# A fused image-and-text transformer layer with experts: embedding and projection stages joined into twelve windows

### Which function is being tuned?

```python
# x: 32 images 3x96x96; x_txt: 32 x 128 atom numbers (0..118); D = 192
p = patches(x)                                   # 36 patches of 16x16x3 an image
p = layernorm(p, ln1_g, ln1_b) @ W_lin + b_lin   # 768 -> 192
p = layernorm(p, ln2_g, ln2_b)
h = concat([cls, p]) + pos                       # 37 image tokens
h = concat([h, atom_table(x_txt)], axis=1)       # 37 + 128 tokens
q, k, v = split(layernorm(h) @ w_qkv)            # 12 heads of 16
o = softmax(q @ k.T * 192**-0.5) @ k             # values are k
h = h + o @ w_out
y = layernorm(h)                                 # the expert of a token: argmax(y @ Ws + bs)
h = h + prob_max * (gelu(y @ W1[e] + b1[e]) @ W2[e] + b2[e])   # 8 experts, 768 wide
```

### What was edited?

- The patch mean is folded into the weights: `wlg` loses its row means and the mean over rows, so that ACT only cuts out a window (`xni`), and DVE scales after the product (`y_out`).
- A window is a tile: 96 rows, one patch column of 16 images, are normalized, placed and projected with no passage through DRAM. One loop of windows on each engine holds patches, norms and projections, a step apart.
- Projected parts are written image by image into `ptm` and `pts` in SBUF. The loop loads moving parts from `ptm` by DMA and uses `pts` and `ptm` as stationary operands where they lie; only values, logits and the row itself go to DRAM (`vimg`).
- The class token joins tile 0 (120 rows) and is copied to every image. Tokens are counted column of patches by column, so token numbers are permuted.
- V and router logits become one product; PSUM banks of the projections are single instead of double. Loads, set-up work and small products change order and engine.

```diff
-PER = 3
-TILES = 1 + -(-B // PER)
+NWIN = 2 * G
+NT0 = NWIN + 1
+PR = B // 2 * G
+NR = NIMG + 1
-            return NAT if t == 0 else min(PER, B - PER * (t - 1)) * NIMG
+            return NAT + 1 if t == 0 else PR
...
 # SP
-                sp.dma_start(st[s][:].rearrange("p w g n -> p (w g n)"), pimg[src][:, 0:3 * HG * NIMG])\
-                    .then_inc(part_in[s], 16)
-                sp.dma_start(mv[s][:, :, NAT:SK],
-                             pimg[src][:, 2 * HG * NIMG:5 * HG * NIMG].rearrange("p (w n) -> p w n", n=NIMG))\
-                    .then_inc(part_in[s], 16)
+                if i == 0:
+                    for done in (tile_k2, tile_q1, tile_ql):
+                        sp.wait_ge(done, 1 + G * (h + 1))
+                    sp.wait_ge(cls_put, h + 1)
...
+                sp.dma_start(mv[s][:, :, NAT:SK], ptm[h][:, i, :, 0:NIMG]).then_inc(part_in[s], 16)
...
+            def window_out(i):
+
+                h, w = divmod(i, G)
+                sp.wait_ge(tile_v, i + 2)
+                sp.dma_start(vimg[h * IH:(h + 1) * IH, G * w:G * w + G, :], vt[w][:]).then_inc(win_out[w], 16)
...
+            for i in range(G):
+                window_out(i)
...
+            for n in range(XS):
+                load(Turn(n))
+            for i in range(G, NWIN):
+                window_out(i)
...
 # POOL
+            def deviations(i):
+
+                parts = (((P - 8, 0, 1), (PR, 1, 2)) if i == 0 else ((PR, 0, 2),) if i < NWIN else ((PR, 0, 1),))
+                pool.wait_ge(tile_mean, i + 1)
+                if i < NWIN:
+                    pool.wait_ge(y_square, i + 1)
+                for n, a, b in parts:
+                    last = pool.tensor_scalar(varp[0:n, i, a:b], mvp[0:n, i, 1 + a:1 + b], EPS, None, ALU.add)
+                last.then_inc(dev_var, 1)
+                pool.wait_ge(dev_var, i + 1)
+                for n, a, b in parts:
+                    last = pool.tensor_tensor(rstdp[0:n, i, a:b], varp[0:n, i, a:b], halfs[0:n, a:b], ALU.pow)
+                last.then_inc(dev_rstd, 1)
...
+            for j in range(NWIN + 3):
+                if j < NWIN:
+                    patch_deviation(j)
+                if 0 <= j - 1 < NT0:
+                    deviations(j - 1)
+                    tile_normal(j - 1)
...
+                if 0 <= j - 2 < NT0:
+                    tile_scale(j - 2)
+                if 0 <= j - 1 < NWIN:
+                    place(j - 1)
+                if 0 <= j - 2 < NT0:
+                    tile_second(j - 2)
...
 # ACT
+            for j in range(NWIN + 4):
+                if 0 <= j - 1 < NWIN:
+                    y_squares(j - 1)
+                if j < NWIN:
+                    patch_turned(j)
...
+                if 0 <= j - 1 < NT0:
+                    tile_round(j - 1)
+                if j + 1 < NWIN:
+                    patch_window(j + 1)
+                if 0 <= j - 2 < NT0:
+                    tile_values(j - 2)
...
+                if 0 <= j - 1 < NT0:
+                    tile_firsts(j - 1)
...
 # DVE
+            last.then_inc(w_step, 1)
+            dve.wait_ge(w_step, 1)
+            dve.tensor_reduce(rowm[:], wlg[:], AX.X, ALU.add).then_inc(w_step, 1)
+            dve.wait_ge(w_step, 2)
+            dve.scalar_tensor_tensor(out=wlg[:], in0=spread(rowm[:].unsqueeze(2), 2, D), scalar=-1.0 / D, in1=wlg[:],
+                                     op0=ALU.mult, op1=ALU.add).then_inc(w_step, 1)
...
+            for j in range(NWIN + 2):
+                if j < 2:
+                    same_atoms(dve, 2 + j)
...
+                if j + 1 < NWIN:
+                    stats_of_patches(j + 1)
+                if 0 <= j - 1 < NWIN:
+                    y_scale(j - 1)
+                if 0 <= j - 1 < NT0:
+                    tile_rest(j - 1)
+                if j < NWIN:
+                    y_out(j)
+                if j < NT0:
+                    tile_moments(j)
+                if 0 <= j - 1 < NT0:
+                    tile_stacks(j - 1)
...
 # PE
+            for j in range(NWIN + 2):
+                if j < NWIN:
+                    patch_transpose(j)
+                if 0 <= j - 1 < NT0:
+                    tile_transpose(j - 1)
+                if j < NWIN:
+                    patch_embed(j)
+                if j in SMALLS:
+                    small_product(4 + SMALLS.index(j))
+                if 0 <= j - 1 < NT0:
+                    tile_project(j - 1)
+            for done in (tile_k1, tile_k2, tile_q1, tile_ql, tile_qm, tile_v):
+                pe.wait_ge(done, NT0)
+            pe.wait_ge(cls_put, 2)
+            pe.wait_ge(late_ready, 6)
             pe.wait_ge(banks_ready, 1)
```

More of the change, by code:

```diff
@@ L262, in build @@
-        IH = B // 2
[L263 to L281, removed]
-        g1 = sbe("g1", [P, 2, C])
-        b1v = sbe("b1v", [P, 2, C])
@@ L284, in build @@
-        bl_all = sbe("bl_all", [P, D])
[L285 to L296, removed]
@@ L310, in build @@
[L310 to L321, removed]
@@ L351, in build, with sba @@
         hot = [sb(f"hot{i}", [NAT, P]) for i in range(2)]
+        attend_ctx = ExitStack()
+        def sba(name, shape, dt=F32):
+            return attend_ctx.enter_context(nc.sbuf_tensor(name, shape, dt))
+        mv = [sba(f"moving{i}", [P, 3 * HG, SK], F16) for i in range(XS)]
+        V = [sba(f"v{i}", [P, 2, H, 32]) for i in range(XS)]
+        attend_ctx.close()
+        R = [sb(f"r{i}", [P, ROW + D - P]) for i in range(RS)]
+        xe = [sb(f"xe{i}", [P, 2 * P]) for i in range(2)]
+        xeh = [sb(f"xeh{i}", [P, 2, P], F16) for i in range(2)]
@@ new lines, in build, with sbe @@
+        xel = [sb(f"xel{i}", [P, P], F16) for i in range(2)]
+        hf = [sb(f"hf{i}", [P, FC, P]) for i in range(2)]
+        hh = [sb(f"hh{i}", [P, FC, P], F16) for i in range(2)]
+        hl = [sb(f"hl{i}", [P, FC, P], F16) for i in range(2)]
+        res = [sb(f"res{i}", [P, D]) for i in range(3)]
+        embed_ctx = ExitStack()
+        def sbe(name, shape, dt=F32):
+            return embed_ctx.enter_context(nc.sbuf_tensor(name, shape, dt))
+        IH = B // 2
+        xi = [sbe(f"xi{i}", [PR, C, PATCH * IMG]) for i in range(2)]
@@ new lines, in build @@
+        wlg = sbe("wlg", [P, 2 * C, D])
+        rowm = sbe("rowm", [P, 2 * C])
+        g1 = sbe("g1", [P, 2, C])
+        b1v = sbe("b1v", [P, 2, C])
+        bl_all = sbe("bl_all", [P, D])
+        bias_all = sbe("bias_all", [P, D])
+        biasm = sbe("biasm", [P, 1])
+        mean_w = sbe("mean_w", [P, P])
+        b2r = sbe("b2r", [E, D])
+        b2s = sbe("b2s", [E, D])
+        b2h = sbe("b2h", [E, D], F16)
+        b2l = sbe("b2l", [E, D], F16)
+        sti = sbe("sti", [PR, NWIN, C, 6])
@@ new lines, in build @@
+        mvi = sbe("mvi", [PR, NWIN, 2])
+        vari = sbe("vari", [PR, NWIN])
+        rstdi = sbe("rstdi", [PR, NWIN])
+        xni = [sbe(f"xni{i}", [PR, C * 2, P]) for i in range(2)]
+        xTi = [sbe(f"xTi{i}", [P, C * 2, PR]) for i in range(2)]
+        yi = [sbe(f"yi{i}", [PR, D]) for i in range(2)]
+        g2_all = sbe("g2_all", [P, D])
+        b2_all = sbe("b2_all", [P, D])
+        posr = sbe("posr", [PR, G, D])
+        cfg_s = sbe("cfg_s", [NAT, NCFG])
+        cfg2 = sbe("cfg2", [NAT + 1, 2, 32])
@@ new lines, in build @@
+        cfgT = sbe("cfgT", [32, 2, NAT + 1])
+        emb = sbe("emb", [NCFG, 2, D])
+        clsp = sbe("clsp", [2, D])
+        to_last = sbe("to_last", [2, NAT + 1])
+        txt = sbe("txt", [B, P], I32)
+        txt_f = sbe("txt_f", [B, P])
+        txt_neg = sbe("txt_neg", [B, P])
+        txtT = sbe("txtT", [P, B])
+        mask = sbe("mask", [B, NAT], F16)
+        stp = sbe("stp", [P, NT0, 6])
+        mvp = sbe("mvp", [P, NT0, 3])
+        varp = sbe("varp", [P, NT0, 2])
+        rstdp = sbe("rstdp", [P, NT0, 2])
@@ new lines, in build @@
+        stdp = sbe("stdp", [P, NT0])
+        xnp = [sbe(f"xnp{i}", [P, D]) for i in range(2)]
+        xh = [sbe(f"xh{i}", [DK, 2, NAT + 1], F16) for i in range(2)]
+        xl = [sbe(f"xl{i}", [DK, 2, NAT + 1], F16) for i in range(2)]
+        kh = [sbe(f"kh{i}", [P, HG * (NAT + 1)], F16) for i in range(2)]
+        wvl_hi = sbe("wvl_hi", [DK, 2, D + E], F16)
+        wvl_lo = sbe("wvl_lo", [DK, 2, D + E], F16)
+        b1r = sbe("b1r", [E * FC, P])
+        vt = [sbe(f"vt{i}", [PR, VW]) for i in range(G)]
@@ new lines, in build @@
+        gap = sbe("gap", [P, GAP])
+        with nc.sbuf_tensor("same", [P, B, NAT], BF16) as same:
+            pass
+        ptm = [sbe("ptm0", [P, IH, 3 * HG, NR], F16)]
+        pts = [sbe("pts0", [P, IH, 2 * HG, NR], F16)]
+        with ExitStack() as early:
+            wl = early.enter_context(nc.sbuf_tensor("wl", [P, 2, C, D], F32))
+            wqkv = early.enter_context(nc.sbuf_tensor("wqkv", [DK, 2, 2 * D], F32))
+            wdup = early.enter_context(nc.sbuf_tensor("wdup", [DK, 2, 2 * H, 2, DH], F32))
@@ new lines, in build @@
+        ptm.append(sbe("ptm1", [P, IH, 3 * HG, NR], F16))
```

(238 more changed lines are left out.)

774 lines of the change are left out of this document (258 added, 516 removed).

### Where does the old version spend its time?

The page is one execution under the profiler, slowest core; times in us unless marked ns, Lnnn a source line. Parts: engine busy times, 40 slices in busy tenths (PEclk is TensorE's granted clock), DMA queues, the critical chain, the costliest instruction groups (busy, mean ns, idle before and its releaser), DMA issues.

```text
span 659.6 us, 26548 instructions
## 1 busy us (share of the span) xinstructions
PE 527.6 (80%) x9566; PEld 466.0 (71%) x9567; DVE 472.4 (72%) x1429; ACT 399.1 (61%) x1051; POOL 342.7 (52%) x458
## 2 busy tenths in 40 slices
PE   1678358953798899898888888984099999999994
PEld 1578358952577677677777766762099999999994
DVE  6698426343478889898988878765467888788783
ACT  0132025421677789898888878872077777777772
POOL 9457634220047778787867777787212222222222
PEclk9698859575689999999989999996589999999997
DMA  9500123553324445544434444210312222222220
GB/s 228 119 4 1 50 60 93 157 167 55 70 56 91 97 101 100 100 100 100 99 88 90 87 99 97 79 43 23 96 41 66 68 62 70 66 56 70 58 56 6
DMA packets 102915, 52.30 MB, mean 79 GB/s; under 512 B 65937, under 2 KB 98449, under 8 KB 102820
## 3 DMA queue, kind: packets, MB, share of 16 engines
q1 hardware_dynamic: 92498, 40.77, 27.9%
q0 software_dynamic: 8032, 8.38, 4.0%
q10 hardware_dynamic: 2290, 1.86, 1.2%
HBM read 34.43 MB, written 17.20 MB: 78 GB/s over the span
## 4 chain that ended last, share of the span: by engine, by line
PE 48%; POOL 13%; DVE 10%; DMA 9%; issue 9%; ACT 4%; SPq 4%; ACTq 1%; POOLq 0%; DVEq 0%
PE bank L1835 10%; PE bank L1629 5%; PE bank L1722 5%; DMA vimg<-vt 4%; PE bank L1709 3%; POOL otl L843 3%; PE bank L1813 3%; DMA txt<-in_x_txt 3%; PE bank L1818 2%; PE bank L1817 2%; PE bank L1815 2%; PE bank L1814 2%; PE bank L1712 2%; PE bank L1516 2%; ACT pa L905 2%
## 5 line engine op out<-in xcount | busy, mean ns | idle before, releaser
L854 POOL DMA_INDIRECT out<-res,r x49 | 48.4, 987 | 138.6 <-DVE res L1469 135.3
L905 ACT ACTIVATE pa<-bank,seen_now 119x468 f32<-119x468 f32 x128 | 83.1, 649 | 47.5 <-PE bank L1629 46.4
L1040 ACT ACTIVATE hf<-bank,b1T 128x128 f32<-128x128 f32 x294 | 81.1, 375 | 33.2 <-PE bank L1818 33.2
L1294 DVE TENSOR_REDUCE mxa<-bank 119x3 bf16<-119x468 f32 x128 | 81.5, 636 | 18.4 <-PE bank L1642 18.2
L1629 PE MATMUL bank<-moving,k1T 32*64 32x156 f16 (+1 forms) x768 | 71.0, 238 | 19.0 <-ACT pa L905 9.2
L1835 PE MATMUL bank<-w_hi,hh 128*128 x294 | 72.3, 246 | 0.0
L1835 PE MATMUL bank<-w_lo,hh 128*128 x294 | 72.3, 246 | 0.0
L1835 PE MATMUL bank<-w_hi,hl 128*128 x294 | 72.3, 246 | 0.0
L1462 DVE TENSOR_TENSOR hl<-hf,hh 128x384 f16<-128x384 f32 x98 | 54.6, 559 | 24.0 <-ACT hh L1045 22.3
L1629 PEld LDWEIGHTS bank<-moving,k1T 32*64 32x64 f16 (+1 forms) x768 | 43.5, 106 | 38.9 <-issue 27.9
L1629 PE MATMUL bank<-q,tabm 32*64 32x156 f16 (+1 forms) x768 | 69.8, 234 | 0.0
(11 more groups left out here) (274 smaller groups left out, 2095.9 us busy)
## 6 DMA issues: line engine op xcount, KB each, us to landing
wstage<-in_L_ffn_W SPq DMA_DIRECT2D x32, 192.0 KB, 4.0
r<-routed SPq DMA_DIRECT2D x49, 96.5 KB, 1.9
wstage<-in_L_ffn_W SPq DMA_DIRECT2D x16, 288.0 KB, 4.1
pimg<-pt SPq DMA_DIRECT2D x10, 416.2 KB
xi<-in_x SPq DMA_DIRECT2D x6, 576.0 KB, 13.2
part<-pimg SPq DMA_DIRECT2D x32, 83.2 KB
moving<-pimg SPq DMA_DIRECT2D x32, 83.2 KB
tok<-txtd SPq DMA_DIRECT2D x32, 59.5 KB
```

Of the source, the lines that this page charges most:

```text
L905: act.activation(pa[a.slot(2)][j][:], bank[4][0:NAT, 0:HG * SK], ACT.Exp, scale=float(D) ** -0.5 / QK_SCALE ** 2, bias=gone).then_inc(exp_ ...
L1040: last = act.activation(hf[s][:, fc, :], bank[2 + 2 * s + c][:, m * P:(m + 1) * P], ACT.Gelu, bias=b1T[:, bass.ds(ex * FC + fc, 1)], scale ...
L1294: dve.tensor_reduce(mxa[f.slot(2)][0:NAT, :, 32 * j + DH], bank[7][0:NAT, 0:HG * SK].rearrange("p (g n) -> p g n", g=HG), AX.X, ALU.max).t ...
```

### How long did it take before?

| | before |
|---|---|
| runs, median (lowest to highest) | 661.45 us (655.78 to 670.82) |
| profiled execution, own time / span | 661.45 / 659.6 us |
| busy: PE, DVE, ACT, POOL | 527.6, 472.4, 399.1, 342.7 us |
| 0 to 50 us: PE, DVE, POOL busy | 26.32, 37.19, 31.89 us |
| 50 to 150 us: PE, DVE busy | 68.83, 47.52 us |
| 250 to 440 us (attention): PE, DVE busy | 169.10, 161.93 us |
| 440 to 660 us (experts mostly): PE busy | 184.17 us |
| granted PE clock over the profiled run | 0.889 |

### What did the forecast say?

Pipeline bound by latency in a recurrence of twelve windows: first full step at 38 us, eleven steps of 8.7 us; attention starts 5 us earlier, its start saves 4 and about 6, in sum 15 us: 646 us, range 626 to 664.

### Did it help?

Run time went up by 1.4%.

| | before | after |
|---|---|---|
| median of 12 runs (lowest to highest) | 662.08 us (655.78 to 670.82) | 674.15 us (665.32 to 679.72) |
| ratio to before, 95% interval | | 1.0142 [1.0085, 1.0199] |
| profiled execution, own time / span | 661.45 / 659.6 us | 676.88 / 675.1 us |
| busy: PE, DVE, ACT, POOL | 527.6, 472.4, 399.1, 342.7 us | 537.4, 464.5, 408.9, 354.2 us |
| first and second product of a window with the patch weights | 28.38, 32.39 us | 29.12, 44.80 us |

The kernel became slower by 1.4%.

A forecast was written before the change was run, and what follows sets the result against it.

The forecast's parts named there:

- The start to compare with: Before the change, attention's first product was taken to run at 155.44 us, its first 19 us at clock 0.50.
- Attention starts near 150, 5 us earlier: End of the window pipeline: 38 us, eleven steps 96, two without patches 12, small products 4; attention then starts.
- The step: Window pipeline, from one Q to the next: 8.1 us, near 8.7 with hand-overs, PE about two thirds busy.
- The chain: Links counted in order within a step: q1's copy, square, two POOL steps, normalization, transposes, patch product, K and Q; 8.1 us.
- The front: Weight preparation ahead of the steps (row means, table, counts on DVE): grows some 10 us, first full step at 38.
- The warm start: Attention's start: a PE that has been busy need not run 12.71 us of work at half clock, worth about 6.
- parts that lie ready: Attention's start: four images' parts lie ready, so it costs less, estimate 4 us.
- The way to the other side: Window steps: idle PE granted half clock, step 13 us, attention near 195, kernel 690 us; slower was given 0.08.

### Why was the prediction wrong?

The prediction was 646 us, faster by 15; measured were 674.15, slower by 12. The main cause of the slower kernel: the joined pipeline ties its steps into one chain, in which a window's square stands on ACT behind the copies of the previous tile's K and Q, and the next normalization on POOL waits for that square though its own tile needs none of it. PE idles through it, and is granted half clock in many steps. With that one instruction moved ahead of the copies the changed kernel took 646.07 us, a ratio of 0.970 to the kernel before where the change as it was had 1.014. That it lands on the forecast's 646 is chance: the forecast had that link in its chain.

- **The start to compare with was misread; this step failed first.** The prediction took 155.44 us as attention's first product before the change. At that row the chain of waits that ended last passed through attention, after PE had waited for the load for the second image. The first product ran much earlier:

```profile
144.05 0.33 PE L1642 MATMUL bank<-moving,qmT 32*64 32x156 f16 x2 [4.62 <-DVE bank L1279]
...
155.44 0.33 PE L1642 MATMUL bank<-moving,qmT 32*64 32x156 f16 x2 [5.54 <-DMA seen_now<-seen]
```

  "Attention starts near 150, 5 us earlier" was by the prediction's own numbers 6 us later. That is 11.4 us of the error.
- **The step was right in size, in part by luck.** A chain of 8.7 us a step was forecast, from ACT's copy, the square, three POOL instructions, the transposes, the patch product and K and Q. Measured: 8.93 on average, but made of 7.34 at full clock and of more, mostly 9 to 12, where half clock was granted in part or small set-up products stood between. Single terms were off both ways: the normalization on POOL took 1.19 us where 0.83 had been taken from another instruction, K and Q 1.54 at full clock where 2.6 had come from a stretch at 0.72.
- **The chain was taken as given.** The prediction listed the previous tile's copy ahead of the square as if data required it. Only the order of the program on ACT requires it, together with POOL's taking the variances of the tile and of the next window in one instruction. It summed the chain and did not ask which links are data. With the square moved, the mean step is 7.04 us; at full clock it is 5.89, and POOL is its limit.
- **The front was mis-sized.** The first full step, which starts with tile 0's transposes, was forecast at 38 us, for the longer preparation of the weights; it came at 44.40. The weights held up the first patch product by only 0.74 us (29.12 against 28.38). PE then stood idle for 12.59 us, until DVE's atom counts and low weight half, POOL's set-up and then tile 0's normalization were done. With the atom counts, the first statistics and a weight's low half done in DVE's waits, tile 0's transposes came at 36.33, and the kernel's ratio went from 1.014 to 1.002.
- **The warm start did not come.** A PE that has been busy was to spare attention half clock, 6 us. After the change the granted clock was 0.59 from 147 to 156 us and 0.50 from 156 to 175, as it had been 0.50 at attention's start before. The other term, parts that lie ready, was put at 4 us: 3.8 were won between attention's first product and the first scatter of a row of tokens, and PE's wait of 5.54 us for the second image's load is gone. That this wait makes up the 3.8 is not shown.
- **The way to the other side was named, and too dear.** Half clock was to make every step 13 us and the kernel 690 us. It came in a part of the steps, and there not for the whole step. Ten matmuls a step, added for nobody, took the granted clock from 0.78 to 0.94 and the kernel to 659.31 us, a ratio of 0.989.

In sum, on the profiled executions, which are 15.4 us apart: 11.4 us of misread start, 8.3 of a later end of the pipeline (158.31 against 150) and 6.2 that attention's start did not save make 25.9 of the 30.4 us between 15 faster and 15.4 slower. Most of the rest, 4.3 us, lies between the first and the last scatter, where the traces differ as much among themselves.

The Trainium skill, TensorE: Matmul & The Clock Gate, section "HAM oscillation — how this bites in real kernels", tells of a loop whose waits for DMA throw PE back to half rate round after round. The traces agree in part: the granted clock from 44 to 128 us was 0.78 with the waits and 0.94 with the added matmuls in them, but some steps with the same waits ran at 1.00 (116 to 130 us of the changed kernel). Whether the four engines' waits or the clock came first in a given step is not told apart.

### What carries over to other kernels?

When stages are joined into one loop, write down the chain from one round to the next, and mark each link as data or as mere order on an engine; here one link of the second kind, 1.45 us a step at full clock, decided between 1.4% slower and 3% faster. Take the start of a stage from its first instruction, not from where the chain of waits last passes through it. A chain that leaves PE idle can be paid twice, once in waiting and once in clock, as here (7.34 us a step at full clock, 8.93 on average), so the step is to be costed at both levels.

### What was not expected of the hardware?

- The same step ran for long stretches at either of two speeds: 7.3 us at a granted clock of 1.00 in the changed kernel (second row), and 10.3 us at 0.67 with the front reordered (first row). Full clock is 2.4 GHz, and 0.50 is 1.2. In the slow steps the patch product ran at 0.50 (112.1 to 116.5 us) and K and Q at 0.66 (116.5 to 118.9), and the next product began at 0.50 again. PE's wait for the normalized rows was alike in both, some 2.5 us a step. PE is busier in the slow stretch because the same matmuls take longer. Why one stretch stayed fast and the other slow is not shown.

```profile
102.00:142.00 40.00, 30.34 (x242) 27.32 (x241) 12.77 (x37) 11.77 (x37) 18.95 (x38) 0.67 0.17 33
```

```profile
115.90:130.50 14.60, 9.66 (x124) 9.19 (x124) 7.54 (x23) 6.60 (x20) 10.28 (x20) 1.00 0.35 56
```

- DVE and POOL hold each other up. In the changed kernel one comparison of DVE took 3.32 us where four in a row took 4.33 with POOL idle (front reordered); POOL's addition ran through most of it. POOL's next instruction, the addition for a variance, in turn took 1.11 us from 39.59 and ended 0.07 after that comparison; at 44.78 the same instruction took 0.22. The first two rows are DVE's, of the changed kernel and of the reordered one, the third is POOL's of the changed kernel:

```profile
37.31 3.32 DVE L528 TENSOR_TENSOR same<-con,txtT 128x952 bf16<-128x952 f32 x1
```

```profile
15.27 4.33 DVE L528 TENSOR_TENSOR same<-con,txtT 128x952 bf16<-128x952 f32 x4 [2.36 <-ACT tab L906]
```

```profile
37.01 2.60 POOL L803 TENSOR_TENSOR posr<-posr,b_all 96x1152 f32<-96x1152 f32 x1
```

  The Trainium skill, SBUF — State Buffer, section "SBUF: two separate sides", says that DVE and GpSimd (POOL) share a pair of ports, and that the one that starts first holds it for its whole instruction while the other waits; for a DVE instruction with two inputs in SBUF, such as the comparison, this holds against a GpSimd instruction that reads SBUF, such as the addition. The rows agree: POOL's addition had started first and ended at 39.61, and 1.02 us later the comparison was done, near the 1.08 that one of the four took (4.33 / 4).
